# Parts of x kept in one compact bfloat16 tile, stored after K and V and loaded for Q

## The diff under test

The high part of x and of its sums is now copied too, by ScalarE (`x_copy`, seven copies of 128 x 512 a step), into a compact tile `xp` that holds the high and low parts side by side; the matmuls read both from there. Four float32 sum tiles become two, `xs0` and `xs1`, each used for two sums in turn. For K/V steps 1 to 15 the tile is stored to HBM (`store_parts`, in two pieces, parts 0 to 4 and 5 to 6; 1.8 MB a step), and steps 1 to 15 of Q load it back (`load_parts`) in place of x, with no `x_sum`, `x_lo` or `x_copy`. There is one `xp`, so a part of the next step is written after the product that reads it is done. Small tiles are placed anew to make room.

```diff
+    xpd = nc.dram_tensor("xpd", [NM, 128, 2, 7, 512], BF16, kind="Internal").ap()
...
-              [(f"xS{i}", [128, 4, 128], F32) for i in (1, 2, 3, 4)] + [("xlo", [128, 7, 4, 128], BF16)])
+                            ("xs0", [128, 4, 128], F32), ("xs1", [128, 4, 128], F32),
+                            ("xp", [128, 2, 7, 4, 128], BF16)])
+    xhi, xlo = xp[:, 0, :, :, :], xp[:, 1, :, :, :]
...
     def sync_program(e):
+        def store_parts(m):
+            for k, (a, b) in enumerate(((0, 5), (5, 7))):
+                e.wait_ge(v_xl, n_xl(m) + b)
+                e.wait_ge(s_xh, n_xh(m) + b)
+                e.dma_start(out=xpd[m, :, :, a:b, :].rearrange("p h i t -> p h (i t)"),
+                            in_=xp[:, :, a:b, :, :].rearrange("p h i c t -> p h (i c t)")).then_inc(d_xp[k], 16)
+        def load_parts(n, k):
+            a, b = ((0, 5), (5, 7))[k]
+            e.wait_ge(t_x, 7 * (NM + n - 1) + b)
+            e.dma_start(out=xp[:, :, a:b, :, :].rearrange("p h i c t -> p h (i c t)"),
+                        in_=xpd[n, :, :, a:b, :].rearrange("p h i t -> p h (i t)")).then_inc(d_xp[k], 16)
...
         for m in range(NM):
             if m >= 1:
                 load_x(m + 1)
+                store_parts(m)
...
-        load_x(NM + 1)
+        for k in range(2):
+            e.wait_ge(d_xp[k], 16 * (NM - 1))
         e.wait_ge(t_kv, NM)
...
         load_wo(0, range(2, 6))
-        load_x(NM + 2)
+        load_parts(1, 0)
+        load_parts(1, 1)
...
         for n in range(NM):
-            if 1 <= n < NM - 2:
-                load_x(NM + n + 2)
+            if 1 <= n < NM - 1:
+                load_parts(n + 1, 0)
+                load_parts(n + 1, 1)
...
     def tensor_program(e):
         def product(w, i, wt, bank, adds, first=None):
-            hi = x_hi(w, i)
+            hi = xhi[:, i, :, :]
...
         def q_product(n, i):
-            e.wait_ge(v_xl, n_xl(NM + n) + X_NEED[i])
+            if n == 0:
+                e.wait_ge(v_xl, n_xl(NM) + X_NEED[i])
+                e.wait_ge(s_xh, n_xh(NM) + X_NEED[i])
+            elif i in (0, 5):
+                e.wait_ge(d_xp[i // 5], 16 * (NM - 1 + n))
...
     def scalar_program(e):
+        def x_copy(w, i):
+            if w == 1 and i == 6:
+                e.wait_ge(t_x, 3)
+            elif w == 2:
+                e.wait_ge(t_x, 8)
+            elif w > 2:
+                e.wait_ge(t_x, 7 * (w - 1) + i + 1)
+            if w > 1:
+                e.wait_ge(d_xp[i // 5], 16 * (w - 1))
+            if i in (0, 4, 5):
+                for sem, n in x_landed(w):
+                    e.wait_ge(sem, n)
+            else:
+                e.wait_ge(v_xs, 4 * (w - 1) + {2: 1, 3: 2, 1: 3, 6: 4}[i])
+            e.activation(xhi[:, i, :, :], x_top(w, i), AF.Identity).then_inc(s_xh, 1)
...
         for m in range(2, NM):
+            x_copy(m, 5)
             side(m, 0)
             k_start(m)
+            x_copy(m, 6)
             side(m, 1)
...
             v_start(m)
+            x_copy(m + 1, 0)
             k_exp(m, 1)
             side(m, 4)
+            x_copy(m + 1, 2)
             side(m, 5)
+            x_copy(m + 1, 1)
+            x_copy(m + 1, 3)
             side(m, 6)
             v_c11(m)
+            x_copy(m + 1, 4)
             side(m, 7)
...
     def vector_program(e):
         def x_sum(w, n):
...
+                if w > 1:
+                    e.wait_ge(s_xh, n_xh(w - 1) + 3)
+                    e.wait_ge(v_xl, n_xl(w - 1) + 3)
+                    e.wait_ge(v_xs, 4 * (w - 1))
+                e.tensor_tensor(xs[0][:], a11, a21, op=OP.subtract).then_inc(v_xs, 1)
...
                 e.wait_ge(v_xs, 4 * (w - 1) + 2)
+                e.wait_ge(s_xh, n_xh(w) + 2)
+                e.wait_ge(v_xl, n_xl(w) + 2)
+                e.tensor_tensor(xs[0][:], xs[1][:], a11, op=OP.subtract).then_inc(v_xs, 1)
...
         for n in range(2, NM):
...
-            if more:
-                x_lo(w, 0)
             ln1_mean(n - 2, 1)
...
-            if more:
-                x_sum(w, 3)
-                x_lo(w, 2)
...
-            if more:
-                x_sum(w, 1)
-                x_sum(w, 2)
-                x_lo(w, 1)
-                x_lo(w, 3)
             q_c21(n)
...
-            if more:
-                x_lo(w, 4)
-                x_lo(w, 5)
             q_norm(n, 0)
-            if more:
-                x_sum(w, 4)
-                x_lo(w, 6)
             q_norm(n, 1)
```

More of the change, by code:

```diff
@@ L44 @@
 AT_COM = 0
-AT_W = 1376
+AT_W = 1248
 AT_WV = AT_W + 57344
 AT_X = AT_WV + 57344
-AT_KV = AT_X + 31744
+AT_KV = AT_X + 34816
 AT_RA = AT_KV + 8256
@@ L221, in build_program @@
     m = stack(AT_COM, AT_W, [("ident", [128, 128], F32), ("b1_c", [128, F4C], F32), ("db1", [128, NJ], F32),
[L222 to L225, removed]
+                              ("misc", [128, 8], F32), ("ksrow", [8, 128], F32)])
+    ident, b1_c, db1, misc, ksrow = (m[n] for n in ("ident", "b1_c", "db1", "misc", "ksrow"))
+    thr, epsc, hs, gsum2, bmx = misc[:, 0:4], misc[:, 4:5], misc[:, 5:7], misc[0:2, 7:8], misc[0:1, 3:4]
     m = stack(AT_X, AT_KV, [("xa0", [128, NP, 128], F32), ("xb0", [128, NP, 128], F32),
-                            ("xa1", [128, NP, 128], F32), ("xb1", [128, NP, 128], F32)] +
-              [(f"xS{i}", [128, 4, 128], F32) for i in (1, 2, 3, 4)] + [("xlo", [128, 7, 4, 128], BF16)])
-    xa, xb, xlo = two(m, "xa"), two(m, "xb"), m["xlo"]
-    xS1, xS2, xS3, xS4 = (m[f"xS{i}"] for i in (1, 2, 3, 4))
+                            ("xa1", [128, NP, 128], F32), ("xb1", [128, NP, 128], F32),
+                            ("xs0", [128, 4, 128], F32), ("xs1", [128, 4, 128], F32),
+                            ("xp", [128, 2, 7, 4, 128], BF16)])
+    xa, xb, xs, xp = two(m, "xa"), two(m, "xb"), two(m, "xs"), m["xp"]
+    xhi, xlo = xp[:, 0, :, :, :], xp[:, 1, :, :, :]
     m = stack(AT_KV, AT_RA, [("kv0", [128, H // 2 * VW], F32), ("kv1", [128, H // 2 * VW], F32),
@@ L235, in build_program, with x_part, x_top @@
     kvacc, kvd = two(m, "kv"), m["kvd"]
-    def x_hi(w, i):
+    def x_part(w, i):
+        if i in (0, 4):
+            return xa[w % 2][:, i:i + 4, :]
+        if i == 5:
+            return xb[w % 2][:, 4:8, :]
+        return xs[0 if i in (1, 2) else 1][:]
+    def x_top(w, i):
         if i in (0, 4):
@@ L242, in x_hi @@
             return cut(xb[w % 2], "p c (t two) -> p c t two")[:, 4:8, :, 1]
-        return cut({1: xS2, 2: xS3, 3: xS1, 6: xS4}[i], "p c (t two) -> p c t two")[:, :, :, 1]
+        return cut(xs[0 if i in (1, 2) else 1], "p c (t two) -> p c t two")[:, :, :, 1]
     wkT_ = stack(AT_W, AT_WV, [("wkT_", [128, 7, 2, 4, 512], BF16)])["wkT_"]
@@ L258, in build_program @@
                               ("nmk0", [128, H], F32), ("nmk1", [128, H], F32), ("absps", [128, 80], F32),
-                              ("wsl0", [128, D], F32), ("wsl1", [128, D], F32), ("scr0", [128, D], F8),
+                              ("wsl0", [128, D], F32), ("wsl1", [128, D], F32),
                               ("qout0", [128, 8, 512], F8), ("wring", [128, 4, 2, 512], BF16),
@@ L263, in build_program @@
     bk_r, u2k, u3k, u2v, u3v, absps = (m[n] for n in ("bk_r", "u2k", "u3k", "u2v", "u3v", "absps"))
-    scr0, wring, wt1, wt2 = (m[n] for n in ("scr0", "wring", "wt1", "wt2"))
+    wring, wt1, wt2 = (m[n] for n in ("wring", "wt1", "wt2"))
     qout = [m["qout0"]]
@@ L270, in build_program @@
     m = stack(at_wsl, SB_END, [(f"wv{n}0", [128, 2, 512], F32) for n in W_RAW] +
-              [("wvq111", [128, 2, 512], F32), ("wvq121", [128, 2, 512], F32), ("xk", [128, 4, 128], BF16)])
+              [("wvq111", [128, 2, 512], F32), ("wvq121", [128, 2, 512], F32)])
     for n in W_RAW:
         wbuf["v", 0, n] = m[f"wv{n}0"]
-    wbuf["v", 1, "q11"], wbuf["v", 1, "q12"], xk = m["wvq111"], m["wvq121"], m["xk"]
+    wbuf["v", 1, "q11"], wbuf["v", 1, "q12"] = m["wvq111"], m["wvq121"]
+    xk = stack(AT_RA + 8192 + 2 * VPB + 4096 + 4096, at_wsl, [("xk", [128, 4, 128], BF16)])["xk"]
     wbuf["v", 1, "q21"] = stack(AT_KV, AT_RA, [("wvq211", [128, 2, 512], F32)])["wvq211"]
@@ L284, in build_program @@
     gsl = [stack(AT_KV + 4128, AT_RA, [("gsl0", [128, D], F32)])["gsl0"],
-           stack(at_wsl + 8192 + 1024, SB_END, [("gsl1", [128, D], F32)])["gsl1"],
+           stack(at_wsl + 8192, SB_END, [("gsl1", [128, D], F32)])["gsl1"],
            stack(at_wsl + 20480, SB_END, [("gsl2", [128, D], F32)])["gsl2"]]
-    m = stack(at_wsl + 8192 + 1024 + 4096, SB_END, [("bv_h", [128, 512], F32), ("qout1", [128, 8, 512], F8)])
-    bv_h = m["bv_h"]
+    m = stack(at_wsl + 8192 + 4096, SB_END, [("bv_h", [128, 512], F32), ("qout1", [128, 8, 512], F8),
+                                              ("scr0", [128, D], F8)])
+    bv_h, scr0 = m["bv_h"], m["scr0"]
     qout.append(m["qout1"])
@@ L322, in build_program @@
                               ("kvTh", [128, NP, 128], BF16), ("kvTl", [128, NP, 128], BF16),
```

(85 more changed lines are left out.)

## What the kernel has to compute

```python
q, k, v = x @ Wq.T + bq, x @ Wk.T + bk, x @ Wv.T + bv     # 16 heads of 64
q, k = exp(q - max(q)), exp(k - max(k))                   # max over a head's 64 values
kv = sum over tokens of outer(k, v);  k_sum = sum over tokens of k
y = (q @ kv) / (q @ k_sum + 1e-6)
x = layernorm(x + y @ Wo.T + bo)
x = layernorm(x + relu(x @ Wq1.T + b1) @ Wq2.T + b2)      # Wq1, Wq2 ternary
```

## The kernel as it stood

| | |
|---|---|
| time, median of 2 runs | 2922.53 us (2920.75 to 2924.31) |
| time of the profiled execution | 2926.55 us |
| its span, slowest core | 2925.0 us (cores 2910.7 to 2925.0) |
| TensorE matmul busy | 2855.5 us, 98% |
| VectorE busy | 2107.3 us, 72% |
| ScalarE busy | 902.1 us, 31% |
| GpSimd busy | 559.0 us, 19% |
| granted TensorE clock | 0.995 to 0.996 of full speed on every core |
| moved by DMA | 433.94 MB, 148 GB/s |
| chain that ended last | TensorE 85%, VectorE 5%, issue 3%, DMA 3%, ScalarE 2% |

### Profiler output for the unedited kernel

How to read it: one execution, slowest core, us unless ns; L and a number is a source line. 1 busy time by engine, 2 the same in 40 slices (tenths; PEclk the granted TensorE clock), 3 DMA queues, 4 the chain that set the end, 5 groups by cost and what they waited for, 6 DMA issues and landing times.

```text
span 2925.0 us, 49098 instructions; the slowest of 8 cores (2910.7 to 2925.0 us)
## 1 busy us (share of the span) xinstructions
PE 2855.5 (98%) x17623; PEld 1669.6 (57%) x17752; DVE 2107.3 (72%) x2601; ACT 902.1 (31%) x1499; POOL 559.0 (19%) x474
## 2 busy tenths in 40 slices
PE   8999999999899999999999999999999999999998
PEld 3444444444444444447888888888844444444443
DVE  7866688888887877775766666665567767777673
ACT  4444301102343343335444334433311111111112
POOL 0001133331233222221111111111121212121110
PEclk9999999999999999999999999999999999999999
DMA  6687633355545544547544443443553333333331
GB/s 195 180 224 237 206 106 118 119 183 153 136 129 138 147 142 129 123 137 245 157 143 137 158 158 124 163 143 125 199 166 117 143 116 144 128 132 130 130 130 44
DMA packets 243951, 433.94 MB, mean 148 GB/s; under 512 B 81072, under 2 KB 163008, under 8 KB 233728
## 3 DMA queue, kind: packets, MB, share of 16 engines
q1 hardware_dynamic: 203520, 283.17, 32.3%
q0 software_dynamic: 40192, 147.61, 14.5%
HBM read 270.29 MB, written 143.66 MB: 142 GB/s over the span
## 4 chain that ended last, share of the span: by engine, by line
PE 85%; DVE 5%; issue 3%; DMA 3%; ACT 2%; SPq 1%; DVEq 0%; POOL 0%; ACTq 0%; another core or an unknown queue 0%; POOLq 0%
PE p L1062 13%; PE p L1060 13%; PE p L1106 13%; PE p L1105 13%; PE p L861 7%; PE p L862 7%; PE p L859 7%; DMA gsl<-w2r 2%; PE p L1005 2%; PE p L1003 2%; PE p L1001 2%; PE p L1000 1%; PE p L1002 1%; PE p L1004 1%; SPq L557 1%
## 5 line engine op out<-in xcount | busy, mean ns | idle before, releaser
L1060 PE MATMUL p<-boph,w1s 128*128 128x256 bf16 x3584 | 784.5, 273 | 3.2 <-ACT x1T L1309 2.3
L1062 PE MATMUL p<-bopl,w1s 128*128 128x256 f16 x3584 | 784.5, 273 | 0.0
L1060 PEld LDWEIGHTS p<-boph,w1s 128*128 128x128 fp8e4 x3584 | 350.4, 98 | 46.1 <-issue 4.4
L1062 PEld LDWEIGHTS p<-bopl,w1s 128*128 128x128 fp8e4 x3584 | 350.9, 98 | 41.2
L1105 PE MATMUL p<-w2b,fS 128*128 128x512 fp8e4 x768 | 293.1, 382 | 3.9 <-DVE rb L2222 3.9
L1106 PE MATMUL p<-w2b,lS 128*128 128x512 fp8e4 x768 | 293.2, 382 | 0.0
L1106 PE MATMUL p<-w2b,lA 128*128 128x512 fp8e4 x512 | 194.4, 380 | 0.0
L1105 PE MATMUL p<-w2b,fA 128*128 128x512 fp8e4 x512 | 194.2, 379 | 0.0
L2078 DVE TENSOR_TENSOR lA<-fA 128x2048 f16<-128x2048 f32 x48 | 139.8, 2912 | 68.1 <-DMA fA<-hd 68.1
L2603 POOL DMA_DIRECT2D hd<-st x128 | 93.4, 735 | 420.6 <-ACT st L1366 384.9
L2078 DVE TENSOR_TENSOR lS<-fS 128x2048 f16<-128x2048 f32 x64 | 165.4, 2585 | 4.8
(11 more groups left out here) (330 smaller groups left out, 5863.5 us busy)
## 6 DMA issues: line engine op xcount, KB each, us to landing
hd<-st POOLq DMA_DIRECT2D x128, 512.0 KB, 6.0
fA<-hd SPq DMA_DIRECT2D x64, 1024.0 KB, 6.8
gsl<-w1r SPq DMA_DIRECT2D x32, 512.0 KB, 5.4
gsl<-w2r SPq DMA_DIRECT2D x32, 512.0 KB, 6.0
wsl<-w1r SPq DMA_DIRECT2D x32, 512.0 KB, 3.7
xt<-xtm SPq DMA_DIRECT2D x32, 512.0 KB, 4.3
x1bd<-x POOLq DMA_DIRECT2D x32, 512.0 KB, 3.6
x1td<-x1T POOLq DMA_DIRECT2D x32, 512.0 KB, 4.4
```

The lines of the kernel that those rows point to most:

```text
L1060: e.matmul(bank[:, 0:256], w1s[:, j, i, c, :], boph[g % 2][:, i, c, :], start=(not adds and c == 0), stop=False, skip_group_check=adds)
L1062: last = e.matmul(bank[:, 0:256], w1s[:, j, i, c, :], bopl[g % 2][:, i, c, :], start=False, stop=(c == 3), skip_group_check=adds)
```

## On the chip

The kernel now needs 1.3% more time.

| | before | after |
|---|---|---|
| median of the runs beside each other | 2923.94 us | 2963.47 us |
| ratio, 95% interval | | 1.0131 (1.0113 to 1.0148) |
| span by core | 2910.7 to 2925.0 us | 2942.9 to 2961.7 us |
| granted TensorE clock by core | 0.995 to 0.996 | 0.990 to 0.993 |
| TensorE's first K matmul of step 1 | 55.7 us | 56.0 us |

The kernel is about 38 us slower. The lower part of the table, from the slowest core of each trace (core 4 before, core 1 after), says where: 37 us are lost by the end of the K/V phase, about 1 us in Q, and 1.5 us come back behind it (the two spans differ by 36.7 us).

What follows compares the result with a forecast made beforehand. TensorE was taken to bound the kernel where the change acts, busy 98% of the span. From 2922.5 us, 14 saved in Q, 8.5 added by a new wait and 4 for K/V and the start gave 2921 us, between 2906 and 2940.

Steps and rivals of the forecast that it cites:

- TensorE bounds the kernel, so VectorE's saving counts only at TensorE's waits: Q phase: 8 to 9 us of VectorE work per step of about 40 us goes away, nearly all in TensorE's shadow.
- K/V and the start cost 4 us more: K/V steps and start: ScalarE's seven copies, some 4.5 us a step, with 1.8 MB of stores, add 4 us in all.
- The wait that should grow was at u2k: K/V steps: ScalarE, waiting in order for weight slabs, was 3.6 us late at u2k; this should grow.
- A new wait of 8 to 9 us at the second Q step, behind the output-weight loads: Second Q step: parts issued at about 666 us land near 677 us, a new wait of about 8 to 9 us.
- 14 us taken back from waits early in Q: Early Q: TensorE's waits of 7.4 us for normalized x, 3.8 and 1.7 us for the merged matrix, and smaller ones.
- The strongest way to slower: K/V: copies, stores and slabs hold TensorE 4 us or more in each of fifteen steps, about 2985 us; chance 0.03.
- A K/V step was taken to last 43 us: K/V phase: ScalarE's seven copies were set at some 4.5 us in a step of 43 us.

## Looking back

### Why the prediction was wrong

The forecast was 2921 us, within 2906 to 2940; the kernel took 2963.5. The main cause of the loss is the 1.8 MB store of each K/V step: put alone into 13 of the steps of the kernel before, it cost 33 us (ratio 1.0113), and with its bytes cut to almost nothing the changed kernel was only 6 us over before (1.0020).

- **TensorE bounds the kernel, so VectorE's saving counts only at TensorE's waits: right.** VectorE lost 140 us of work, and the Q phase took no less time for it.
- **K/V and the start cost 4 us more: this term failed.** It was 37 us. The prediction named the right parts, ScalarE in order, weight slabs and 1.8 MB of stores, but priced only the copies (4.5 us a step) and gave the store no cost of its own. It is the other way round. With the copies cut to one column, TensorE's wait for ScalarE stayed at 22.1 us. The store went into SyncE's queue right behind 1 MB of x and right ahead of two slabs of feed-forward weights. ScalarE had to scan these before it came to u2v, its copy of the first accumulator of V, which holds back TensorE's next sum into that bank. In K/V step 4, the store moved that copy from 22.0 to 26.7 us after the issue of x, and with 64 bytes a partition in place of the parts it came at 20.4 us. The Trainium skill, page "DMA: Bandwidth & Descriptors", section "Queues, rings and completion order", says that each DMA engine takes the descriptors of a ring in ring order. The trace agrees: the first slab issued behind the full store was scanned 19.0 us after the issue of x, behind the store of 64 bytes a partition 11.8 us, and with the store issued behind the slabs 16 us of the loss were gone.
- **The wait that should grow was at u2k, ScalarE's copy of the first accumulator of K: the wrong one.** It fell from 3.6 to 0.7 us; the one at u2v grew from 2.3 to 25.4. The trace of the kernel before already showed how little room there was: ScalarE sat 95 us waiting for slabs, and was up to 2.1 us late at u2v.
- **The loss was thought of as waits alone; the clock was missing.** Behind the five largest waits at u2v (2.8 to 6.7 us) and one of 3.8 us for a part of x copied by ScalarE, the matmuls started 0.43 us apart instead of 0.216, which is 1.2 GHz instead of 2.4; behind one other wait of 2.8 us they did not. That cost 10 us beside 27 us of waits. From 60 us on, the slowest core of the kernel before had no wait in K/V over 2.7 us, and no matmul there ran at the lower clock. The Trainium skill, page "TensorE: Matmul & The Clock Gate", section "Wait — 56ns, not 53.3ns?", gives 426.7 and 215.7 ns as the distances of 512-column matmuls at the two levels; the trace agrees with both.
- **A new wait of 8 to 9 us at the second Q step, behind the output-weight loads: right, slightly small.** The parts of the second Q step could be loaded only behind the output weights. SyncE's issues and TensorE in the kernel after:

```profile
700.21 1.94 SPq L624 DMA_DIRECT2D wox<-wod  x4
702.25 0.76 SPq L582 DMA_DIRECT2D xp<-xpd  x1
```

```profile
705.36 0.38 PE L898 MATMUL p<-wqT_,xp 128*128 128x512 bf16 x1
716.34 0.58 PE L895 MATMUL p<-wqT_,xp 128*128 128x512 bf16 x1 [10.60 <-DMA xp<-xpd]
```

  The load landed 14 us after its issue and TensorE waited 10.6 us, again followed by matmuls at 1.2 GHz. No later Q step waited for its parts, as forecast.
- **14 us taken back from waits early in Q: too much.** TensorE's waits in Q other than the new one fell from 16.1 us (7.4 for the first normalized x, 5.5 for the merged matrix, 3.2 for two others) to 6.3. The rows of the kernel after, 660 to 1,400 us:

```profile
PE p L1041 <- DVE ml L2022: 1.9, 2, 1.6
PE p L1041 <- DMA qTl<-ql: 1.8, 1, 1.8
PE p L1058 <- ACT x L1388: 1.5, 1, 1.5
PE p L1025 <- DVE ml L2022: 0.6, 2, 0.3
PE p L1025 <- DVE x L1851: 0.5, 1, 0.5
```

  So 10 us came back, the new wait took 10.6, and Q took about 1 us longer in all.
- **The strongest way to slower, copies, stores and slabs coupled through in-order queues, was half right.** The path was this one, without the copies as its cause. The size, 4 us in each of fifteen steps, missed both ways: the waits at u2v came in five steps, which are among those with slabs, and were 2.8 to 6.7 us long, with the lower clock behind each. It got a chance of 3 in 100, and the range ended at 2940.
- **A K/V step was taken to last 43 us.** From step 3 on it lasts 38 to 41 us in the kernel before, which changes nothing in the forecast.

What stays open: which part of the path the stored bytes fill, the reading of the tile, the DMA engines or the writing to HBM. SyncE's own issue time is not it: with 64 bytes a partition its two issues still took 3.48 us in K/V step 4 (4.42 with all bytes), and the long wait was gone. An issue from another queue, or a second tile, was not tried. Nor was the last 6 us of the kernel without the stored bytes (2 to 9 by the interval) taken apart.

### What to carry to other kernels

A transfer that nobody waits for still has a price if its queue also carries loads that an in-order engine needs soon: look in the trace at what is issued right behind it, and whether its consumer already waits there (here 95 us on slabs) and already holds up the engine that bounds the kernel (here by up to 2.1 us). Price new bytes in the step where they move, not by the mean DMA share, and when TensorE's waits grow, add the matmuls that run at half clock behind them. Taking 140 us of work from an engine that is not the bottleneck bought at most the 10 us by which TensorE's waits in Q fell.

### What the runs showed of the hardware

How long an issue kept SyncE did not go by its bytes. The two store instructions of a step (1.3 and 0.5 MB) kept it for 4.42 us at 205.4 us, and with 64 bytes a partition they kept it for 3.48 us in the same step (K/V step 4). In the kernel before, two slab loads (0.5 MB each) issued 1.8 us behind x took 5.68 us, where a load of x of 0.5 MB took 0.42 us. Which limit the slow issues met was not isolated. The stored pieces landed a median of 14.9 and 12.8 us after their issue between 180 and 400 us, against 5.5 us for a 512 KB slab.

The loss through the clock was about 0.4 of that through the waits (10 against 27 us in K and V): behind the wait of 6.0 us that ended at 231.7 us the matmuls stayed at 1.2 GHz until 236.7 us, which is 2.5 us lost on top.
